# Two routed expert layers: bias rows loaded once, and a slot table from rounded operands in parts of eight picks

**Trace summary.** One profiled execution on the slowest core, in us unless ns is written; L12 is line 12 of the kernel. 1 busy time (PEld: TensorE's weight loads), 2 busy tenths in 40 slices (PEclk: granted clock), 3 DMA queues, 4 the chain that ended last, 5 costly groups with the idle time before them and its releaser, 6 DMA issues.

```text
span 1325.0 us, 19280 instructions
## 1 busy us (share of the span) xinstructions
PE 1174.1 (89%) x7110; PEld 861.2 (65%) x7110; DVE 519.6 (39%) x1257; ACT 464.7 (35%) x1067; POOL 479.0 (36%) x498
## 2 busy tenths in 40 slices
PE   4767999999959899999999999999948999999985
PEld 3666999999945444444545445434448888888884
DVE  5763222211128876675767657412060000110000
ACT  4111222211100455555555565663303333333331
POOL 1241111111122475666757556660002332333331
PEclk9956999999986799999999999999958999999998
DMA  6254888888830000000000000011007999999994
GB/s 209 76 199 150 283 297 289 295 302 313 309 137 0 1 1 1 1 17 1 1 17 1 1 1 17 21 62 71 0 0 255 328 317 308 317 317 294 305 308 130
DMA packets 53977, 197.18 MB, mean 149 GB/s; under 512 B 8538, under 2 KB 34396, under 8 KB 38012
## 3 DMA queue, kind: packets, MB, share of 16 engines
q1 hardware_dynamic: 41358, 175.00, 37.3%
q0 software_dynamic: 10464, 18.36, 5.8%
q10 hardware_dynamic: 2062, 2.60, 0.6%
HBM read 179.54 MB, written 16.38 MB: 148 GB/s over the span
## 4 chain that ended last, share of the span: by engine, by line
PE 62%; DMA 20%; DVE 8%; issue 5%; ACT 2%; POOL 1%; SPq 0%; POOLq 0%; ACTq 0%
DMA out<-Z,SI 17%; PE PQ L408 14%; PE PB L513 8%; PE PB L422 7%; PE PQ L498 7%; PE PB L482 5%; PE PQ L552 4%; PE PB L286 4%; PE PB L503 4%; DVE Z L900 3%; PE PQ L482 3%; PE PB L373 2%; DMA V<-in_ctx 1%; PE PQ L286 1%; DMA Z<-xn,SI 1%
## 5 line engine op out<-in xcount | busy, mean ns | idle before, releaser
L408 PE MATMUL PQ<-Z,WS 128*128 128x128 f32 x2720 | 328.8, 277 | 12.9 <-issue 11.8
L408 PEld LDWEIGHTS PQ<-Z,WS 128*128 128x128 f32 x2720 | 323.5, 194 | 25.5 <-issue 19.2
L422 PE MATMUL PB<-WS,Z 128*128 128x256 f32 x992 | 234.3, 379 | 0.0
L900 DVE TENSOR_REDUCE Z<-PB 128x1 f32<-128x402 f32 x340 | 183.4, 567 | 88.0 <-PE PB L482 86.6
L422 PEld LDWEIGHTS PB<-WS,Z 128*128 128x128 f32 x992 | 179.1, 190 | 19.3
L498 PE MATMUL PQ<-QS,KS 128*128 128x512 f32 x416 | 173.7, 439 | 7.1 <-ACT Z L1112 4.3
L1050 ACT ACTIVATE Z<-PQ,WS 128x128 f32<-128x128 f32 x312 | 89.2, 368 | 204.6 <-PE PQ L408 182.6
L498 PEld LDWEIGHTS PQ<-QS,KS 128*128 128x128 f32 x416 | 77.6, 192 | 105.4 <-issue 60.3
L482 PE MATMUL PB<-KS,QS 128*128 128x402 f32 x340 | 133.2, 404 | 14.2 <-DVE Z L900 5.6
L1112 ACT ACTIVATE WS<-PQ 128x512 f32<-128x512 f32 x208 | 109.6, 604 | 83.5 <-PE PQ L498 83.4
L1112 ACT ACTIVATE Z<-PQ 128x512 f32<-128x512 f32 x208 | 109.5, 603 | 82.0 <-PE PQ L498 81.9
(11 more groups left out here) (240 smaller groups left out, 1207.2 us busy)
## 6 DMA issues: line engine op xcount, KB each, us to landing
WS<-in_w SPq DMA_DIRECT2D x62, 1024.0 KB, 5.1
WS<-in_w SPq DMA_DIRECT2D x23, 2048.0 KB, 8.2
WS<-in_w SPq DMA_DIRECT2D x39, 1028.0 KB
Z<-in_b SPq DMA_DIRECT2D x39, 128.0 KB
xn<-WS SPq DMA_DIRECT2D x32, 128.0 KB, 1.7
X<-in_x SPq DMA_DIRECT2D x4, 512.0 KB, 10.4
WS<-yd SPq DMA_DIRECT2D x4, 512.0 KB, 6.3
out<-X SPq DMA_DIRECT2D x4, 512.0 KB, 2.9
```

What stands on the lines that cost most here:

```text
L408: t = e.matmul(bank[:, j * P:j * P + P], w[:, k, o:o + P], FXT[i % 2][:, k * P:k * P + P], start=k == 0, stop=k == 1)
L422: t = e.matmul(y, FS[c % 4][:, j * P:j * P + P], w[:, 4 * n + j, :], start=n == 0 and j == 0, stop=n == 1 and j == 3)
L900: e.tensor_reduce(MP[j % 2][:, i:i + 1], PB[bank_of["pc", r]][:, 0:PIECE], AX.X, ALU.max).then_inc(v_pc, 1)
```

**Old kernel.**

| what | value |
|---|---|
| median of three runs | 1328.11 us |
| the profiled execution | 1326.77 us |
| its span on the core | 1325.0 us |
| PE busy, share of the span | 1174.1 us, 89% |
| DVE, ACT, POOL busy | 519.6, 464.7, 479.0 us |
| second routing: end of the last one-hot of picks (L718) | 965.19 us |
| second routing: rank products on PE begin (L364) | 966.67 us |
| second slot table: PE from, to | 981.11, 995.05 us |
| second experts: first products after the gather (L286) | 999.15 us |
| second experts: last out scatter issued (L1183) | 1313.92 us |
| bias rows in the second experts | 39 loads of 128 KB |

**Computes.**

```python
x = x + tanh(g_xattn[0]) * L0_xattn(layernorm(x), ctx_2048, ...)      # projection + depooled context
x = x + tanh(g_ffn[0])   * L0_ffn(layernorm(x), ...)                  # 8 experts, 1 pick per row
x = x + tanh(g_xattn[1]) * L1_xattn(ctx_2048, layernorm(x), ...)      # 8 heads, 1601 keys
x = x + tanh(g_ffn[1])   * L1_ffn(layernorm(x), ...)                  # 8 experts, 2 picks per row

def L1_ffn(x, rw1, rb1, rw2, rb2, w1, b1, w2, b2):
    logits = silu(x @ rw1 + rb1) @ rw2 + rb2
    k_logits, k_index = top_k(logits, 2)
    k_prob = softmax(k_logits)
    out = 0
    for e in range(8):
        we = sum(where(k_index == e, k_prob, 0), axis=-1)
        out = out + we[:, None] * (silu(x @ w1[e] + b1[e]) @ w2[e] + b2[e])
    return out
```

**Patch.** The slot table's operands become float32r (rounded f32). Row numbers are exact in it; a probability is split into a rounded part and the remainder, so that a pick has three value blocks instead of two, each one column wider (NT + 1). DVE builds the table's operands in parts of eight picks (columns of 128) and signals PE after each, where hot and both value blocks were built for all picks first. The rank products wait for the one-hots of the picks alone. POOL waits for the row numbers alone. The eight bias rows of the second experts are loaded in one transfer of 1 MB into the buffer of x, after x is stored to `out`, and DVE reads the expert's row there by a register.

```diff
+        KSW = KS.rearrange("p h k -> p (h k)")
+        prh, prl = KSW[:, 8192:8192 + 2 * NC], sm(2 * NC)
-        FB = [Z0[:, 3584 + 256 * i:3840 + 256 * i] for i in range(2)]
+        B2 = X.rearrange("p c d -> p (c d)")[:, 0:E * D]
...
         def slot_table(l):
-            nt, cc = (NT0, NT1)[l], NC * (1 + l)
-            lanes = WS[1][:, 4096 - cc * P:4096].rearrange("p (q n) -> p q n", n=P)
-            hot = WS[1][:, 4096:4096 + cc * nt].rearrange("p (q t) -> p q t", t=nt)
-            vals = (WS[1][:, 4608:4608 + 2 * cc * nt] if l == 0 else VW[:, 0:2 * cc * nt])
-            return lanes, hot, vals.rearrange("p (q s t) -> p q s t", s=2, t=nt)
+            n, cc = (NT0, NT1)[l] + 1, NC * (1 + l)
+            lanes = KSW[:, 0:cc * P].rearrange("p (q n) -> p q n", n=P)
+            hot = WS[1][:, 4096:4096 + cc * n].rearrange("p (q t) -> p q t", t=n)
+            vals = KSW[:, 4096:4096 + 3 * cc * n].rearrange("p (q s t) -> p q s t", s=3, t=n)
+            return lanes, hot, vals
...
             def ranks(l):
-                e.wait_ge(v_oh[l], 1)
+                e.wait_ge(v_oh[l], 1 + l)
...
             def tables(l):
-                    t = e.matmul(PB[6][:, 0:2 * nt], lanes[:, q, :], vals[:, q, :, :].rearrange("p s t -> p (s t)"),
+                    t = e.matmul(PB[6][:, 0:3 * nt + 3], lanes[:, q, :], vals[:, q, :, :].rearrange("p s t -> p (s t)"),
                                  start=q == 0, stop=q == cc - 1)
...
                 def pick(k, m, done=None):
-                    vc.step(e, e.tensor_tensor(oh[:, k * NC:(k + 1) * NC, :], iota,
-                                               tt.unsqueeze(2).broadcast_to([P, NC, E]), ALU.is_equal))
+                    e.tensor_tensor(oh[:, k * NC:(k + 1) * NC, :], iota,
+                                    tt.unsqueeze(2).broadcast_to([P, NC, E]), ALU.is_equal).then_inc(v_oh[l], 1)
+                    e.wait_ge(v_oh[l], k + 1)
...
-                e.tensor_scalar(pr[:, 0:cc], pr[:, 0:cc], tg[:, 2 + l:3 + l], None, ALU.mult).then_inc(v_oh[l], 1)
+                vc.step(e, e.tensor_scalar(pr[:, 0:cc], pr[:, 0:cc], tg[:, 2 + l:3 + l], None, ALU.mult))
+                vc.step(e, e.tensor_copy(prh[:, 0:cc], pr[:, 0:cc]))
+                e.tensor_tensor(prl[:, 0:cc], pr[:, 0:cc], prh[:, 0:cc].bitcast(F32), ALU.subtract)
                 e.wait_ge(t_rank[l], 1)
...
-                vc.step(e, e.tensor_tensor(hot, CT[:, C_IOT:C_IOT + nt].unsqueeze(1).broadcast_to([P, cc, nt]),
-                                           tile[:, 0:cc].unsqueeze(2).broadcast_to([P, cc, nt]), ALU.is_equal))
                 for k in range(picks):
                     vc.step(e, e.tensor_tensor(row[:, k * NC:(k + 1) * NC], CT[:, C_TP:C_TP + NC],
                                                lane[:, k * NC:(k + 1) * NC], ALU.subtract))
-                e.scalar_tensor_tensor(vals[:, :, 0, :], row[:, 0:cc].unsqueeze(2).broadcast_to([P, cc, nt]),
-                                       float(P - 1), hot, ALU.add, ALU.mult)
-                e.tensor_tensor(vals[:, :, 1, :], hot, pr[:, 0:cc].unsqueeze(2).broadcast_to([P, cc, nt]), ALU.mult)
                 for q in range(0, cc, 8):
-                    e.tensor_tensor(lanes[:, q:q + 8, :], iota128.unsqueeze(1).broadcast_to([P, 8, P]),
-                                    lane[:, q:q + 8].unsqueeze(2).broadcast_to([P, 8, P]), ALU.is_equal).then_inc(v_slot[l], 1)
+                    part = slice(q, q + 8)
+                    wide = [P, 8, nt + 1]
+                    vc.step(e, e.tensor_tensor(hot[:, part, :], CT[:, C_IOT:C_IOT + nt + 1].unsqueeze(1).broadcast_to(wide),
+                                               tile[:, part].unsqueeze(2).broadcast_to(wide), ALU.is_equal))
+                    e.scalar_tensor_tensor(vals[:, part, 0, :], row[:, part].unsqueeze(2).broadcast_to(wide),
+                                           float(P - 1), hot[:, part, :], ALU.add, ALU.mult)
+                    for k, half in ((1, prh.bitcast(F32)), (2, prl)):
+                        e.tensor_tensor(vals[:, part, k, :], hot[:, part, :],
+                                        half[:, part].unsqueeze(2).broadcast_to(wide), ALU.mult)
+                    e.tensor_tensor(lanes[:, part, :], iota128.unsqueeze(1).broadcast_to([P, 8, P]),
+                                    lane[:, part].unsqueeze(2).broadcast_to([P, 8, P]), ALU.is_equal).then_inc(v_slot[l], 1)
...
-                e.tensor_copy(tabp[:, 0:nt], PB[6][:, nt:2 * nt]).then_inc(v_tab[l], 1)
+                vc.step(e, e.tensor_copy(tabp[:, 0:nt], PB[6][:, nt + 1:2 * nt + 1]))
+                e.tensor_tensor(tabp[:, 0:nt], PB[6][:, 2 * nt + 2:3 * nt + 2], tabp[:, 0:nt], ALU.add).then_inc(v_tab[l], 1)
...
                 def out_row(i):
+                    if l == 1:
+                        if i == 0:
+                            e.wait_ge(d_bias, 16)
+                        if i == E:
+                            e.wait_ge(v_eid[l], 1)
+                        if i < E:
+                            bias = B2[:, i * D:i * D + D]
+                        else:
+                            expert = e.value_load(eidi[0:1, i:i + 1], min_val=0, max_val=E - 1)
+                            bias = B2[:, bass.ds(expert * D, D)]
...
-                        e.wait_ge(d_bias[i % 2], landed(i, 2))
-                        vc.step(e, e.tensor_tensor(FY[i % 2], y, FB[i % 2], ALU.add))
+                        vc.step(e, e.tensor_tensor(FY[i % 2], y, bias, ALU.add))
...
-                e.wait_ge(v_tab[l], 2)
+                e.wait_ge(v_tab[l], 1)
...
                     e.dma_start(WS[i % 2][:, 4096:6144], w_down[row(i, P), :]).then_inc(d_down[l][i % 2], 16)
-                    if l == 1:
-                        if i >= 2:
-                            e.wait_ge(v_y[l], i - 1)
-                        e.dma_start(FB[i % 2], b12[row(i, 1), :].partition_broadcast(P)).then_inc(d_bias[i % 2], 16)
...
                     stored(12, NC)
                     finished(3)
+                    e.wait_ge(d_res, 64)
+                    e.dma_start(B2, b12.partition_broadcast(P)).then_inc(d_bias, 16)
                     e.wait_ge(t_tab[1], 1)
```

More of the change, by code:

```diff
@@ L35 @@
 C_N = 1354
-SMN = 3048
+SMN = 3080
 def constants():
@@ L181, in build @@
         d_down = [[sem(f"d_down{l}{i}") for i in range(2)] for l in range(2)]
-        d_bias = [sem(f"d_bias{i}") for i in range(2)]
+        d_bias = sem("d_bias")
         d_xl = [[sem(f"d_xl{l}{i}") for i in range(4)] for l in range(2)]
@@ L418, in down @@
                         e.wait_ge(d_down[l][i % 2], landed(i, 2))
+                        if i == 0:
+                            e.wait_ge(v_tab[l], 2)
                         if i >= 2:
@@ L1416 @@
         "w12": blocks(L1_ffn_w2, 8),
-        "b12": arr(L1_ffn_b2, E, D),
+        "b12": arr(L1_ffn_b2, 1, E * D),
     }
```

**Forecast.** Two stretches were taken to matter: PE's lone chain in the second slot table, and PE's waits in the expert loop. Minus 11 (tables, rank products) and minus 7 (loop) make minus 18, from 1328 to 1310 us, range 1298 to 1321.

**After the run.** Change in run time: -1.5%.

The changed kernel takes 1310.42 us (median of four runs, 1307.28 to 1313.24) against 1328.85 us before (four runs). The ratio is 0.9849, with a 95% interval of 0.9815 to 0.9884: 15 to 25 us less. The profiled execution took 1309.08 us, with a span of 1307.0 us.

The account below looks back on a forecast made before the run.

Parts of the forecast that it names:

- the forecast's 18: Whole kernel: minus 11 us from table and rank products plus minus 7 from the expert loop, 1328 to 1310 us.
- Table and rank products: Both routings: second table minus 5 us, first minus 3, rank products minus 1.5 and about as much; together minus 11.
- The forecast's 5: Second experts' slot table: its last products end near 990 instead of 995 us, minus 5.
- PE starts after the first eight picks: Slot table: PE begins after eight picks, beside one instruction per pick instead of two; part of the table's minus 5.
- About as much: First routing: rank products no longer waiting for the probabilities gain about the 1.5 us claimed for the second.
- The loop, forecast 7 us: Second expert loop: 39 bias loads, 5 MB of some 95, leave the DMA engines; minus 7 us.
- A third of PE's 19.5 us of waits: Expert loop: share of PE's waits for first products (11.8 us) and gathered rows (7.7) assumed removed, minus 7.
- the two reasons given for the loop: Expert loop: bias loads leave busy DMA engines, and the weight queue stops waiting for an output row; together minus 7 us.
- The strongest way to slower: Expert loop: earlier weights crowd each scatter by 1 us, 39 in series cost 39, giving 1356 us; slower: 0.07.
- The moved load and DVE's register reads: One 1 MB load moves where DMA is idle; DVE's register loads fall into its idle time; no cost in the sum.

**Why the prediction was right.**

The forecast was 1310 us (1298 to 1321), and the kernel took 1310.42. The main cause of the shorter time is twofold, about half each. Without 39 loads of bias rows on busy DMA engines the second expert loop is 10.4 us shorter in the traces, and the rounded slot tables, with earlier rank products, shorten the way from the routings to the two loops by 11.1 us. Put alone on the kernel before, the bias move took it to 1320.80 us (ratio 0.9935, 0.9909 to 0.9960) and the table to 1320.93 (0.9921, 0.9885 to 0.9957); both together take 1310.42 us against 1328.85. That the total was met within a microsecond is in part luck: in the profiled executions the two terms make 21.5 us and not the forecast's 18, and 3.5 us were lost in stretches that the change does not touch.

Two terms come back below: the last one-hot is the end of DVE's marks of which expert each pick goes to, behind which the changed code begins; the first turned row is PE's first product on gathered rows, with which an expert loop begins.

1. **Table and rank products, forecast 11 us, all on the path.** Measured: 7.35 us from the last one-hot of picks to the first turned row in the second layer (33.96 to 26.61) and 3.74 in the first (21.76 to 18.02), 11.1 in sum. All four traces with the whole new table have 26.6 and 18.0 us, both with the old one 33.9 to 34.0 and 21.8. In the second layer the rank products gave 1.4 us, the table 5.9. The forecast's 5 for it was close because DVE's 2.9 us per eight picks was read rightly from the old rows (measured 2.87), and because the last eight products took 0.25 us each (1.96 in all), near the lower end of the 0.22 to 0.4 that it allowed.

2. **"PE starts after the first eight picks" was named beside the rounding as a source of the table's gain; next to rounding it adds 0.5 us, though alone it gives 3.0.** Less the 1.4 us of the rank products, the second layer's stretch lost 5.9 us with both, 5.4 with rounded operands whose products were all built at once (27.08 us), and 3.0 with parts of eight but full f32 operands (29.55 us, with PE starting 2.9 us sooner after the rank products and taking 13.94 us for its 64 instructions again). The two gains overlap. Rounding halves PE's instructions (32 products in 7.08 us where nothing held PE, against 64 instructions in 13.94); with parts as well, PE is done with eight picks sooner than DVE has the next eight, and waits 0.9 us for each later part. The third value block costs PE nothing that shows.

   The Trainium skill's page "FP8 and Floating Point Precision", section "TensorE Precision Notes", says that true FP32 takes four passes. The traces show two instructions per f32 product and one, in half the time, per rounded product; what happens inside an instruction no run here shows.

3. **"About as much" for the rank products in the first routing was a little high.** From the last one-hot to the scan of the ranks the first layer gained 0.98 us (2.86 to 1.88). There DVE's own two new instructions, which split the probability, run until 99.28 us by the timeline, past the end of PE's rank products (98.61). Another 0.3 us was given back because the chain of a mask flag, not the gather, ends last ahead of the first turned row.

4. **The loop, forecast 7 us, was the term that was sized too small.** A third of PE's 19.5 us of waits was the estimate, and PE's idle time did fall by 30%, from 20.4 to 14.3 us between the first turned row and the last product. The sum left out PE's modelled busy time, 2.5 us less, and the scatters behind PE's last product, 1.9 us less. Why PE's busy time fell with fewer loads beside it no run shows. In repeated runs the same term is 8.6 us (bias move alone, 0.65% of 1329.6) or 9 to 10 us (1319.55 with the loads put back, against 1310.42 for the changed kernel in an earlier series and 1309.63 in the same series with only the wait of the weight queue for an output row put back).

5. **Of the two reasons given for the loop, one holds.** The forecast named DMA time and the wait for an output row in the queue that issues the weights. With 39 unread loads put back that wait for no output row, the changed kernel took 1319.55 us and its loop 324.8, against 325.9 us for the loop before the change and 315.4 after; with the wait put back and no loads, 1309.63 us and 318.6. The trace of the kernel before already showed this wait as 14.1 us over 37 times, at most 0.5 us each, mostly ahead of waits that the queue had anyway. Nor is it the issuing of 39 more loads: 35 of 37 times SP, done with the bias load, still waited for ACT before the next weights, before the change and with the loads put back alike. So it is the DMA engines' time: the weight queue's packets took 240.3 us of all sixteen before and 221.5 after; with the loads put back 240 again (73.9% of 324.8), with the wait put back 221 (69.5% of 318.6). PE turned 18.8 us of freed engine time into 10.4. A likely reason, argued and not tested, is that PE was busy 291 of the 312 us already and had little idle time to lose. Part of the gain probably went through the scatters and the gathers behind them, which another engine issues: POOL waited 169.3 us for earlier scatters before, 125.4 after and 186.3 with the loads put back, and the three other traces of the loop sort the same way (174.5 with the loads, 132.5 and 132.9 without). How the 6.1 us less of idle time divide between late gathers and late weights is not settled, because the profile names no cause for the waits in front of the first products.

   The Trainium skill's page "Trainium Kernel Development and Optimization", section "Key Constraints", says that transfers issued from SP, ACT and POOL run on the same 16 DMA engines and interleave. The traces agree: loads issued by SP lengthened the waits for scatters issued by POOL by 61 us (125.4 to 186.3).

6. **The strongest way to slower, scatters crowded by earlier weights, did not occur.** The median landing of a scatter to `out` was 5.7 us before and after, and the number of scatters that waited for one before them fell from 32 to 25. With the loads put back they were 6.3 us and 36, with only the queue's wait put back 5.8 us and 26: the traffic moves these numbers, and earlier weights don't show in them.

7. **The moved load and DVE's register reads cost nothing that shows.** The 1 MB load was issued at 904 us and landed within 4.4 us, in a stretch in which the DMA engines are otherwise idle. In the loop each of the 39 bias additions still waited for PE's product and nothing else.

**What to carry to other kernels.**

Small loads that repeat in a loop with DMA engines over 90% busy are worth moving out even if nothing ever waits for them: here 4.99 MB were 18.8 us of engine time and about 9 to 10 us of the kernel. A table built by matrix products with few columns (here 46 to 120) is priced by PE's instructions, so an operand split into a rounded part and a remainder, side by side as more columns of one product, can cost less than f32; the place to look is a stretch in which PE's chain runs alone. Two ways to shorten one chain need not add up: starting PE in parts gave 3.0 us alone and rounding 5.4, but both together 5.9, because PE then waits for DVE.

**What the runs showed of the hardware.**

- In the table stretches PE's instructions came every 0.22 us whatever their columns: 46 columns f32 (7.06 us for 32), 78 columns f32 (13.94 for 64), 120 columns rounded (7.08 for 32). In both routings the granted clock was 0.50, the level of 1.2 GHz; in the second PE was busy 16 of 34 us before the change and 10 of 27 after.
- Bias rows, spread over the partitions as rows of 1 KB, moved at an estimated 265 GB/s (4.99 MB in the 18.8 us of the sixteen engines by which the queue's time differs), the rest of that queue, nearly all weights, at 360 GB/s (79.85 MB in 221.5 us). By this estimate, which takes the weights to cost the same in both kernels, a byte of them cost 1.4 times as much as a byte of weights. The queue's time with the loads put back (240 us) less that with the wait put back (221) gives nearly the same.
- Medians are needed at this size of effect: the kernel before spread over 12.9 us in ten runs (1324.35 to 1337.25), the one with the table alone over 13.7 us in seven, the one with the wait put back over 11.5 us in four, the one with the bias move alone over 3.9 us in four. What spreads them was not looked into.
